# Squared norms as one-column products, and a fixed slot list for the fill work of heads 0 to 5

### What is the reference?

```python
sa, ca, ga, sb, cb, gb = chunks of silu(c) @ wmod      # ga, gb: sign times max(abs, 0.25)
h = layernorm(x) * (1 + ca) + sa
q, k, v = h @ Wq + bq, h @ Wk + bk, h @ Wv + bv        # 8 heads of 128
attn = softmax(q k^T / sqrt(128))                      # 4096 x 4096 per head
out1, out2 = attn @ v1, attn @ v2    # v1: heads 0-3 twice, v2: heads 4-7 twice
a = layernorm(out1 - lam * out2) * ln_w + ln_b
x = x + ga * ((0.2 * a) @ Wo + bo)
h = layernorm(x) * (1 + cb) + sb
x = x + gb * (gelu(h @ w1 + b1) @ w2 + b2)
```

### What was edited?

The squared norms were products of a stationary block of 64 columns of ones with 512 moving squares: every row of the result held the same 512 norms. Now each 128 columns of the squares are stationary and one column of ones moves, so that 512 norms land as 128 rows by 4 columns, and the maximum over rows is taken once per head, through a transpose by an identity matrix. In heads 0 to 5 GpSimd computes the squares of the fill, with four buffers for two. The fill of these heads is no longer drawn at a rate with a carry, but laid out for each segment as a list of slots, one per step, that begins in the segment's third step with six matmuls of a projection group.

```diff
-    sqF = [at("sqF%d" % i, CW, BF16, SQ + 1024 * i) for i in range(2)]
+    sqF = [at("sqF%d" % i, CW, BF16, (SQ if i < 2 else RW - 2048) + 1024 * i) for i in range(4)]
...
-    nmx = [const("nmx%d" % i, NC, F32) for i in range(2)]
-    bnd = [const("bnd%d" % i, 4, F32) for i in range(2)]
+    ident_c = const("ident_c", 128, F32)
+    nmx = const("nmx", 4 * NC, F32)
+    bnd = [const("bnd%d" % i, 6, F32) for i in range(2)]
...
-    def norm_mm(b, sq, w, waits):
-        return mm(bank(b)[64 * w:64 * w + 64, :], ones64[:, :], sq[:, :], True, True,
-                  waits, sig=True)
+    def norm_mm(b, sq, n, waits):
+        for i in range(4):
+            k = mm(bank(b)[:, 4 * n + i:4 * n + i + 1], sq[:, i * 128:(i + 1) * 128],
+                   ones64[:, 0:1], True, True, waits if i == 0 else (), sig=i == 3)
+        return k
+    nmxv = nmx[:, :].rearrange("p (n c) -> p n c", c=NC)
     def norms1(c):
-        for h in range(2):
-            for w in range(2):
-                n = 2 * h + w
-                sq_free[n] = k = norm_mm(6 + h, sqA[n], w, [sq_tok[n], free[6 + h]])
-            free[6 + h] = p.op("vector", lambda e, h=h: e.reduce_max(
-                nmx[h][:, c:c + 1], bank(6 + h), axis=AXX), [k])
+        b = 6 + c % 2
+        for n in range(4):
+            sq_free[n] = k = norm_mm(b, sqA[n], n, [sq_tok[n], free[b]])
+        free[b] = p.op("vector", lambda e: e.reduce_max(
+            nmxv[:, :, c], bank(b)[:, 0:16].rearrange("p (n i) -> p n i", i=4), axis=AXX), [k])
     bneg_tok = {}
     bnd_tok = {}
-    def bound_a(h):
+    def bound_a(h, b):
         r = h % 2
-        k = p.op("vector", lambda e: e.reduce_max(bnd[r][:, 0:1], nmx[r][:, :], axis=AXX),
-                 [p.last("dve")])
-        k = ts(bnd[r][:, 1:2], bnd[r][:, 0:1], 1e-30, None, ALU.max, waits=[k])
-        bnd_tok[h] = act(bnd[r][:, 2:3], bnd[r][:, 1:2], AF.Ln, [k])
+        k = p.op("vector", lambda e: e.reduce_max(
+            bnd[r][:, 0:2], nmxv[:, 2 * r:2 * r + 2, :], axis=AXX), [p.last("dve")])
+        k = mm(bank(b)[0:2, 0:128], bnd[r][:, 0:2], ident_c[:, :], True, True, [k, free[b]],
+               sig=True)
+        k = free[b] = p.op("vector", lambda e: e.reduce_max(
+            bnd[r][0:2, 2:3], bank(b)[0:2, 0:128], axis=AXX), [k])
+        k = ts(bnd[r][0:2, 3:4], bnd[r][0:2, 2:3], 1e-30, None, ALU.max, waits=[k])
+        bnd_tok[h] = act(bnd[r][0:2, 4:5], bnd[r][0:2, 3:4], AF.Ln, [k])
...
-        k = mm(bank(b)[:, 0:1], p2m7[:, :], bnd[r][:, 2:3], True, True,
+        k = mm(bank(b)[:, 0:1], p2m7[0:2, :], bnd[r][0:2, 4:5], True, True,
                [bnd_tok[h], free[b]], sig=True)
-        k = free[b] = act(bnd[r][:, 3:4], bank(b)[:, 0:1], AF.Exp, [k], bias=nhl_c[:, 0:1])
-        bneg_tok[h] = ts(Bneg[:, h:h + 1], bnd[r][:, 3:4], -1.0, None, ALU.mult, waits=[k])
+        k = free[b] = act(bnd[r][:, 5:6], bank(b)[:, 0:1], AF.Exp, [k], bias=nhl_c[:, 0:1],
+                          scale=64.0)
+        bneg_tok[h] = ts(Bneg[:, h:h + 1], bnd[r][:, 5:6], -1.0, None, ALU.mult, waits=[k])
...
+    def group(h, w, c, parts):
         b = 7
-        ks, qs, r = kS[h % 3], qS[h % 3], h % 2
-        for c in range(NC):
-            cs = slice(c * CW, (c + 1) * CW)
-            for w, (dst, col) in enumerate(((ks, C_BK), (qs, C_BQ))):
-                kt = 0
-                for n in (2, 1, 1, 2, 1, 1):
-                    for _ in range(n):
-                        k = proj_mm(b, w, h, c, kt, [free[b], k_wb] if kt == 0 else ())
-                        kt += 1
-                    if kt < KT:
-                        yield PURE
-                free[b] = ts(dst[:, cs], bank(b), vecT[:, col + h:col + h + 1], None, ALU.add,
-                             waits=[k])
-                kq_tok[h] = free[b]
-                sq_tok[w] = tt(sqF[w][:, :], dst[:, cs], dst[:, cs], ALU.mult,
-                               [free[b], sq_free[w]])
-                yield
-                yield
-            for w in range(2):
-                sq_free[w] = k = norm_mm(b, sqF[w], w, [sq_tok[w], free[b]])
-            free[b] = p.op("vector", lambda e, c=c: e.reduce_max(
-                nmx[r][:, c:c + 1], bank(b), axis=AXX), [k])
+        dst = (kS, qS)[w][h % 3][:, c * CW:(c + 1) * CW]
+        kt = 0
+        for n in parts:
+            for _ in range(n):
+                k = proj_mm(b, w, h, c, kt, [free[b], k_wb] if kt == 0 else ())
+                kt += 1
+            if kt == KT:
+                col = (C_BK, C_BQ)[w] + h
+                free[b] = kq_tok[h] = ts(dst, bank(b), vecT[:, col:col + 1], None, ALU.add,
+                                         waits=[k])
+                n = 2 * (c % 2) + w
+                sqn_tok[n] = tt(sqF[n][:, :], dst, dst, ALU.mult, [free[b], sq_free[n]],
+                                eng="gpsimd")
             yield
+    def norm_slot(h, c):
+        b, r = 7, h % 2
+        for w in range(2):
+            n = 2 * (c % 2) + w
+            sq_free[n] = k = norm_mm(b, sqF[n], w, [sqn_tok[n], free[b]])
+        free[b] = p.op("vector", lambda e: e.reduce_max(
+            nmxv[:, 2 * r:2 * r + 2, c], bank(b)[:, 0:8].rearrange("p (n i) -> p n i", i=4),
+            axis=AXX), [k])
+        yield
+    def idle(n):
+        for _ in range(n):
             yield
-            if c in between:
-                yield from between[c]
+    def bound_slots(h):
+        bound_a(h, 7)
+        yield
+        yield from idle(2)
+        bound_b(h, 7)
+        yield
+        yield from idle(2)
+    def segment_fill(h, qc):
+        H2 = h + 2
+        j = 2 * h + qc - 2 if h < 4 and qc >= 2 else None
+        bound = h >= 1 and qc == 1
+        if h == 0 and qc == 0:
+            mod2_load(0)
+        if j is not None and j >= 4:
+            g8, gap = (2, 1, 1, 1, 1, 1, 1), 0
+        elif j is not None:
+            g8, gap = (1,) * 8, 0
+        elif bound:
+            g8, gap = (2, 1, 1, 1, 1, 1, 1), 0
+        else:
+            g8, gap = (1,) * 8, 1
+        c = 2 * qc
+        yield from group(H2, 0, c, (6, 2))
+        yield from idle(gap)
+        if qc > 0:
+            yield from norm_slot(H2, c - 1)
+        elif h > 0:
+            yield from norm_slot(h + 1, NC - 1)
+        else:
+            yield from idle(1)
+        yield from group(H2, 1, c, g8)
+        yield from idle(gap)
+        if bound:
+            yield from bound_slots(h + 1)
+        yield from group(H2, 0, c + 1, g8)
+        yield from idle(gap)
+        yield from norm_slot(H2, c)
+        yield from group(H2, 1, c + 1, g8)
+        if j is not None:
+            yield from mod2(j)
...
-                    if kt % 4 == 3 and (i, kt) != (3, KT - 1):
-                        yield PURE
+                if i < 3:
+                    yield
...
-            if kt < KT - 1:
-                yield PURE
+            if 0 < kt < KT - 1:
+                yield
...
-        yield
...
+        yield from norm_slot(7, NC - 1)
+        yield from bound_slots(7)
...
-    rate = [(8 * 18 + (4 if h else 0) + (21 if h < 4 else 0)) / 125 for h in range(6)]
     for g in range(NG + 2):
         m, pos = g // NT, g % NT
         seg = m - 24
         if g < NG:
             emit_qk(g)
-        if seg < 0 or seg == 0 and pos == 0:
-            if g % (NQC * NT) == 0:
-                for _ in fill:
-                    pass
-                fill = head_fill(m // NQC) if seg < 0 else prep67()
-                w1_pe = p.last("pe")
-                acc, tag = 0.0, None
+        if pos == 2 and seg <= 0:
+            for _ in fill:
+                pass
+            w1_pe = p.last("pe")
+            fill = segment_fill(m // NQC, m % NQC) if seg < 0 else prep67()
         if seg < 0:
-            acc += rate[m // NQC]
-            n = int(acc)
-            if pos == 2 and tag:
-                n = 6
-            elif (pos < 2 or pos >= NT - 2) and tag:
-                n = 0
+            n = 1
+        elif seg == 0 and pos < 2:
+            n = 1
         elif seg < 2:
             n = 4 if pos == 2 else 1
         else:
@@ -959,11 +992,7 @@
                 n_tile += k
         if g < NG:
             for i in range(n):
-                if seg < 0:
-                    if pos == 2 and i and not tag:
-                        break
-                    acc -= 1
-                tag = next(fill, None)
+                next(fill, None)
```

More of the change, by code:

```diff
@@ L268, in build_nc @@
     ts(ident_f[:, :], iota_t[:, :], 0.0, None, ALU.is_equal, waits=[k_iota])
+    ts(ident_c[:, :], iota_t[:, :], 0.0, None, ALU.is_equal)
     k_id = ts(ident_b[:, :], iota_t[:, :], 0.0, None, ALU.is_equal)
@@ L483, in build_nc @@
     for h in range(2):
-        bound_a(h)
+        bound_a(h, 6 + h)
     vproj(NC - LAG + 1)
@@ L489, in build_nc @@
         vproj(c)
-    PURE = True
-    def proj_fill(h, between):
+    sqn_tok = {}
+    def group(h, w, c, parts):
         b = 7
-        ks, qs, r = kS[h % 3], qS[h % 3], h % 2
-        for c in range(NC):
```

(27 more changed lines are left out.)

### What did one profiled run look like?

How to read it: one execution, slowest core, us unless ns; L and a number is a source line. 1 busy time by engine, 2 the same in 40 slices (tenths; PEclk the granted TensorE clock), 3 DMA queues, 4 the chain that set the end, 5 groups by cost and what they waited for, 6 DMA issues and landing times.

```text
span 2477.9 us, 43143 instructions; the slowest of 8 cores (2472.4 to 2477.9 us)
## 1 busy us (share of the span) xinstructions
PE 2332.4 (94%) x17044; PEld 1309.0 (53%) x17364; DVE 654.1 (26%) x1209; ACT 1399.7 (56%) x1521; POOL 350.9 (14%) x327
## 2 busy tenths in 40 slices
PE   2899999999999999999899998899999999999999
PEld 1445666665656666666556665444444444444444
DVE  2743212212222222121235666511101020111101
ACT  1645888888888898988877776722120302112130
POOL 1330000000000000000045556411001010101000
PEclk9899999999999999999999999999999999999999
DMA  9713110113312211113145455572111020201101
GB/s 179 242 27 54 27 25 8 27 31 52 48 35 48 44 31 35 35 31 61 47 141 161 143 170 175 193 217 68 35 51 52 35 85 17 69 34 52 48 21 43
DMA packets 108019, 179.52 MB, mean 72 GB/s; under 512 B 37984, under 2 KB 70828, under 8 KB 106288
## 3 DMA queue, kind: packets, MB, share of 16 engines
q1 hardware_dynamic: 88976, 140.57, 17.9%
q0 software_dynamic: 18704, 35.65, 9.3%
q10 hardware_dynamic: 144, 0.52, 0.1%
HBM read 162.04 MB, written 67.12 MB: 92 GB/s over the span
## 4 chain that ended last, share of the span: by engine, by line
PE 87%; issue 4%; DVE 4%; DMA 2%; ACT 2%; POOL 0%; DVEq 0%; SPq 0%; ACTq 0%; POOLq 0%
PE bk L194 44%; PE sc L194 41%; DMA wm<-wmod 2%; PE bk L198 1%; DVE qS L209 1%; PE sc L198 1%; DVE rec L568 1%; DVE ao_ch L205 1%; ACT h2T L201 1%; ACT expT L201 1%; ACT hT L201 0%; DVE sqF L205 0%; DMA xo<-x 0%; DMA ao_scr<-ao_ch 0%; DVE Wo_sb L213 0%
## 5 line engine op out<-in xcount | busy, mean ns | idle before, releaser
L201 ACT ACTIVATE expT<-sc,Bneg 128x1024 bf16<-128x1024 f32 x1024 | 1095.2, 1119 | 228.7 <-PE sc L194 218.7
L194 PEld LDWEIGHTS bk<-v_aug,expT 128*128 128x128 bf16 x8192 | 542.7, 98 | 244.7 <-issue 31.8
L194 PE MATMUL bk<-v_aug,expT 128*128 128x129 bf16 x8192 | 641.5, 221 | 11.6 <-DVE ao_ch L205 6.3
L194 PE MATMUL sc<-qS,kS 128*128 128x512 bf16 x1839 | 563.9, 379 | 17.5 <-issue 7.4
L201 ACT ACTIVATE g<-sc,vecT 128x512 bf16<-128x512 f32 x256 | 175.5, 688 | 646.6 <-PE sc L194 646.6
L194 PE MATMUL sc<-h2F,w1q 128*128 128x512 bf16 x2007 | 441.3, 379 | 5.6 <-ACT g L201 3.5
L194 PEld LDWEIGHTS sc<-h2F,w1q 128*128 128x128 bf16 x2048 | 200.2, 98 | 245.1 <-issue 4.4
L194 PE MATMUL bk<-hT,Wre 128*128 128x512 bf16 x761 | 229.3, 379 | 10.5 <-DVE nmx L519 2.8
L205 POOL TENSOR_TENSOR x1f<-x1f,gbb 128x1024 f32<-128x1024 f32 x32 | 75.5, 2362 | 715.2 <-DMA x1f<-x_scr 715.2
L194 PE MATMUL bk<-w2lo,g 128*128 128x512 bf16 x753 | 172.5, 379 | 0.8
L194 PE MATMUL bk<-w2hi,g 128*128 128x512 bf16 x752 | 172.4, 379 | 0.8
(11 more groups left out here) (136 smaller groups left out, 1440.0 us busy)
## 6 DMA issues: line engine op xcount, KB each, us to landing
xr<-x SPq DMA_DIRECT2D x32, 512.0 KB, 7.0
w_scr<-w POOLq DMA_DIRECT2D x32, 512.0 KB, 5.5
xo<-x SPq DMA_DIRECT2D x32, 512.0 KB, 4.4
x_scr<-xo SPq DMA_DIRECT2D x32, 512.0 KB, 3.8
x1f<-x_scr SPq DMA_DIRECT2D x32, 512.0 KB, 4.2
out<-x1f SPq DMA_DIRECT2D x32, 512.0 KB, 2.9
wms<-wmod POOLq DMA_DIRECT2D x8, 1024.0 KB, 10.9
ao_scr<-ao_ch SPq DMA_DIRECT2D x32, 256.0 KB, 2.8
```

The source lines that it names most:

```text
L194: return p.op("tensor", lambda e: e.matmul(out, lhsT, rhs, start=start, stop=stop, skip_group_check=True), waits, sig)
L201: return p.op("scalar", lambda e: e.activation(out, in_, fn, bias=bias, scale=scale), waits, sig)
```

### How long did it take before?

| | before |
|---|---|
| median of 3 runs | 2477.28 us |
| profiled execution, time | 2479.51 us |
| profiled execution, span of the slowest core | 2477.9 us |
| TensorE busy | 2332.4 us (94%) |
| ScalarE busy | 1399.7 us (56%) |
| VectorE busy | 654.1 us (26%) |
| GpSimd busy | 350.9 us (14%) |
| chain that ended last | PE 87%, issue 4%, DVE 4% |
| one weight load, mean | 98 ns |

### Faster or slower?

| | before | after |
|---|---|---|
| median | 2477.45 us | 2467.49 us |
| lowest | 2476.71 us | 2445.24 us |
| profiled execution, time | 2479.51 us | 2465.43 us |
| span of the slowest core | 2477.9 us (core 2) | 2463.9 us (core 5) |
| span of the other cores in it | 2472.4 us and more | 2436.9 to 2444.7 us, core 4 2461.8 us |

What follows compares the result with a forecast made beforehand. TensorE was taken to bound heads 0 to 5: 24 segments of 35.9 us make 862, plus 10, 5 and about 8, so 885 us against 936; discounted for unevenness to 45 us gained. Forecast 2432 us, range 2414 to 2460.

Steps and rivals of the forecast that it cites:

- a slower pair of cores: Whole kernel: no term for a core whose clock falls; one core's stage times stood for all.
- even fill frees both engines: Heads 0 to 5: one fill matmul in nearly every step, lone empty steps absorbed by two score buffers, TensorE the limit.
- A plain segment: Heads 0 to 5: 32 x 0.88 + 32 x 0.22 plus norms and about 0.3 us waiting, 35.9 us.
- The 0.22 us a fill matmul: Fill of heads 0 to 5: six matmuls end 1.46 us after the first starts, about 0.22 us each.
- ScalarE's 791 us of work: Heads 0 to 5 before: 768 exponential tiles at 1.03 us; the rest of the stretch was 124.7 us idle.
- one-column products are cheap in the fill: Heads 0 to 5: about 0.03 us each, 384 take about 11 us where old norms took 27.5 plus 6.0 idle.
- the work beside the projections: Heads 0 to 5: modulation matmuls add 10 us, bound steps 5, VectorE queues at boundaries about 8.
- The old stretch: Heads 0 to 5 before the change: taken to run from about 207 to 1143 us, 936 us.
- that queue of VectorE: Segment boundaries: four modulation chunks queue VectorE work just ahead of the normalisation, about 8 us lost in all.
- the slower end at 2486 us: One-column products: 98 ns weight load each in the open, 512 cost 50 us, evenness brings nothing; slower given 0.04.

### Why was the prediction wrong, and where it held?

The prediction was 2432 us, 2414 to 2460, and the time was 2467.49 against 2477.45 before: 10 us less where 45 were forecast. Two things made the difference. On cores at full clock heads 0 to 5 became 33 us faster, not 45; and in nine of ten executions a pair of cores at a lowered clock took back about 22 us.

**The step that failed: a slower pair of cores was put at nothing.** The prediction summed the stages of one core at full clock, 885 us for heads 0 to 5 against 936, and took that gain for the kernel's time. It had no term for a core whose clock falls, and gave no reason; the profile before showed no sign of one, with a mean clock of 0.993 or 0.994 on all eight cores. Where the change was first timed, in nine of ten executions one or two pairs of neighbouring cores ran slower, in the profiled one at a granted clock of 0.81 from 121 to 281 us. Its two cores ended at 2461.8 and 2463.9 us, the six others between 2436.9 and 2444.7. That puts the time at 2467 us. Without a slower pair the change measured 2445.24 us there and, on two chips later, 2445.7 to 2447.8 and 2444.0 to 2446.3, inside the predicted range and 12 to 16 us above its middle forecast.

**What brings the clock down stays open.** The new products of the first stage aren't needed for it. In one execution of the change a pair was at 0.81 from 59.2 us, before its first norm product at 68.4 us, and another pair fell to 0.81 at the end of the feed-forward, where nothing was changed. Put alone into the kernel before, these products ran eight times without it, but on a chip on which no kernel had it often. The kernel before has it too: one execution in eleven on that chip, 2497.23 us, with cores 4 and 5 at a mean clock of 0.98. Where the change was first timed, of twelve executions of the kernel before beside it eleven lay between 2476.71 and 2479.4 us and one at 2496.96. In the later runs, on three chips, the change and the variants with its slot list had it in two of 27 executions and the kernel before in one of 22, so they show no link with the code. Why the change had it in nine of ten in the first place was not found; which chip that was isn't known, so the kernel, the chip and its condition at that time can't be told apart. The Trainium skill, "TensorE: Matmul & The Clock Gate", section "Seeing it yourself", tells of a peak-current limit of 13/16 for a whole die that holds as long as dense matmuls last. The level agrees with the 0.81 here; the rest doesn't: two cores of the die had it while the other two stood at 1.00, and it ended at 281 us with TensorE busy 97% of the time behind it.

**Held: even fill frees both engines.** A plain segment was put at 35.9 us and measured 35.6 to 36.4. A step took 1.11 us with one fill matmul and 0.89 without, for 1.10 and 0.88 in the sum, and a lone empty step did not fall back to ScalarE's 1.03. ScalarE's idle time in these heads fell from 124.7 to 89.7 us. With old norms throughout, and only the slots and the squares on GpSimd changed, the kernel took 2456.59 us on a chip where the kernel before took 2477.39; the two weren't tried apart. The 0.22 us a fill matmul is right, though not as it was read: six that end 1.46 us after the first starts make 0.24 each, the last one's run-out included, and it is the difference of the steps, 1.11 - 0.89, that gives 0.22. Nor does ScalarE's 791 us of work with its 124.7 of idle time fill the 936: they make 916, since the idle time was read from 220 to 1140 us alone.

**Held: one-column products are cheap in the fill.** Eight cost 0.20 us in a step, for 0.24 assumed. Heads 0 to 5 took 914.5 us with them and 929.9 with the old products in the same slots, the whole kernel 2444.72 and 2456.59 us (both with the first stage in the old form). In the first stage they bring nothing: with the old form back there the kernel took 2444.29 us against 2446.28, and the attention of the cores at full clock began at 207.7 us against 210.6 (means). There TensorE waits twice, 1.22 and 1.05 us, for the maximum ahead of the transposes by the identity matrix, where nothing else stands between.

**Mis-sized: the work beside the projections.** The six heads were to fall from 936 to 885 us, about 45 after a discount; they fell from 948.0 to 915.0, 33. The old stretch was taken to end with its last fill at 1143 us; it ended at 1158.5. Above 24 plain segments of 36.0 us, the modulation, the bounds and the boundaries cost 51 us where 23 were assumed (10 for the modulation's matmuls, 5 for the bounds, 8 at four boundaries). Segments with a modulation chunk of heads 0 and 1 took 38 us; the five with the bound steps took 38.4 to 38.9, 13 us more than plain ones together; and the four that begin right behind a late modulation chunk of heads 2 and 3 took 39.5 to 43.8, 24 us more together, two of them with a chunk of their own. The sum had priced that queue of VectorE at 2 us a boundary. It costs more since the normalisation waits behind 3.2 us of it, TensorE then waits up to 1.50 us at a time, and behind three of the four boundaries the clock falls from 2.4 to 1.2 GHz for part of the next steps (mean 0.66 from 632 to 637 us); behind the one at 674 us, with the same waits, it stayed at 2.4. In the kernel before it was 1.00 from 220 to 1140 us. With all but one copy moved behind the normalisation the kernel took 2438.0 and 2439.6 us against 2444.0 to 2446.3 (a third execution, with a slowed pair, 2459.6), these four segments fell by 8 us together, and 6.5 us of waiting moved to the norms' reduction, which shares the bank.

**Not borne out:** the slower end at 2486 us, with a weight load of 98 ns in the open for each one-column product; 25 ns each is what the step shows. Put into the kernel before, in the first stage alone, they made it 2484.24 us for 2477.39, at a ratio whose interval (0.9997 to 1.004) includes one; the attention began 2 us later there, and where the other 5 would come from was not found.

### What carries over to other kernels?

When two engines take turns as the limit, price a step by the distance between the starts of its first matmuls for zero, one and two pieces of fill, and spread the fill so that no step needs two; that sum was right to 0.5 us for a plain segment. Then look at what stands in another engine's queue ahead of each hand-over, since there the gain is lost again. For a kernel on all cores, list the clock of every core and of every execution before a difference of one per cent is put down to the code.

### What did the runs show of the hardware?

- A pair of neighbouring cores stood at a granted clock of 0.81 for some 160 us while the other six cores were at 1.00; it cost the kernel about 22 us. It isn't tied to one place: starts at 59.2, at 121 and after 2370 us were seen.
- At four boundaries TensorE waited about 0.7, 1.5 and 0.4 us within 5 us. Behind three of them the clock fell to 1.2 GHz for part of the next 5 us (means 0.66, 0.71 and 0.67), behind the fourth it didn't.
- GpSimd took 1.04 us for a square of 128 x 512 that VectorE did in 0.43, without any wait of TensorE for it, since the reader came a whole projection group later.
